# Two convolution layers recast: 128x32 column tiles, each output phase reading at its own shift

**Profiler page.** How to read it: one execution, slowest core, us unless ns; L and a number is a source line. 1 busy time by engine, 2 the same in 40 slices (tenths; PEclk the granted TensorE clock), 3 DMA queues, 4 the chain that set the end, 5 groups by cost and what they waited for, 6 DMA issues and landing times.

```text
span 2722.0 us, 166526 instructions
## 1 busy us (share of the span) xinstructions
PE 2535.7 (93%) x73594; PEld 1550.5 (57%) x73594; DVE 1957.7 (72%) x3518; ACT 1608.3 (59%) x2903; POOL 276.4 (10%) x188
## 2 busy tenths in 40 slices
PE   4998899999999999999999999999989799997959
PEld 2554456566666667666666765665556355443524
DVE  6766677877777776777777676767856776887874
ACT  3665567677777777777777776766667312120300
POOL 0100021201010000010010000003200032121020
PEclk9999999999999999999999999999999899998979
DMA  6999989999999999999999999986879010001204
GB/s 203 255 252 252 241 237 302 292 238 221 260 257 264 261 256 234 220 249 254 267 267 256 239 234 233 225 207 177 199 171 247 31 59 1 0 1 47 85 24 170
DMA packets 143786, 536.68 MB, mean 197 GB/s; under 512 B 16065, under 2 KB 16865, under 8 KB 142305
## 3 DMA queue, kind: packets, MB, share of 16 engines
q1 hardware_dynamic: 143712, 535.67, 74.5%
HBM read 467.83 MB, written 67.77 MB: 197 GB/s over the span
## 4 chain that ended last, share of the span: by engine, by line
PE 80%; DVE 8%; DMA 6%; issue 3%; ACT 1%; SPq 1%; POOL 1%; DVEq 0%; ACTq 0%
PE pc L1393 23%; PE pc L1378 17%; PE py L1422 8%; PE pc L1493 8%; PE pn L1409 7%; PE pw L1409 5%; DMA patch<-planes_d 4%; PE pc L1576 3%; PE pc L1611 2%; PE pn L1380 2%; PE pw L1380 2%; DMA X<-xt 1%; DVE X L1180 1%; DVE bst L858 1%; DVE mhl L981 1%
## 5 line engine op out<-in xcount | busy, mean ns | idle before, releaser
L1393 PE MATMUL pc<-patch,fwx 64*32 64x512 f16 x24576 | 867.7, 383 | 59.5 <-issue 27.8
L973 DVE TENSOR_TENSOR sqr<-sqr,sqi 128x512 f32<-128x512 f32 x768 | 485.3, 687 | 489.9 <-ACT sqi L754 467.1
L1378 PE MATMUL pc<-patch,fwx 64*32 64x512 f16 x12288 | 727.3, 378 | 4.3 <-DMA patch<-planes_x 2.6
L981 DVE TENSOR_TENSOR mhl<-mag,mhl 128x512 f16<-128x512 f32 x768 | 623.6, 812 | 26.3
L1393 PEld LDWEIGHTS pc<-patch,fwx 64*32 64x32 f16 x24576 | 447.0, 92 | 315.3 <-issue 94.3
L1378 PEld LDWEIGHTS pc<-patch,fwx 64*32 64x32 f16 x12288 | 403.0, 92 | 237.1 <-issue 51.9
L762 ACT ACTIVATE mag<-sqr 128x512 f32<-128x512 f32 x768 | 458.1, 631 | 27.4 <-DVE sqr L973 27.3
L1409 PE MATMUL pn<-patch,fwx 64*32 64x512 f16 x6144 | 443.5, 386 | 6.9 <-issue 6.9
L1409 PE MATMUL pw<-patch,fwx 64*32 64x512 f16 x6144 | 443.9, 386 | 4.7 <-issue 4.7
L1380 PE MATMUL pn<-patch,fwx 64*32 64x512 f16 x6144 | 389.5, 380 | 0.2 <-issue 0.2
L1380 PE MATMUL pw<-patch,fwx 64*32 64x512 f16 x6144 | 386.9, 377 | 0.0
(11 more groups left out here) (199 smaller groups left out, 2618.2 us busy)
## 6 DMA issues: line engine op xcount, KB each, us to landing
patch<-planes_d SPq DMA_DIRECT2D x512, 545.0 KB, 6.8
patch<-planes_x SPq DMA_DIRECT2D x256, 545.0 KB, 7.5
planes_d<-HL SPq DMA_DIRECT2D x12, 714.0 KB, 9.3
HL<-basis SPq DMA_DIRECT2D x32, 256.0 KB, 2.6
out<-X SPq DMA_DIRECT2D x32, 256.0 KB, 2.1
X<-xt SPq DMA_DIRECT2D x24, 256.0 KB, 11.7
wload<-ibasis SPq DMA_DIRECT2D x6, 1024.0 KB, 8.8
planes_d<-HL SPq DMA_DIRECT2D x16, 374.0 KB, 7.7
```

The costliest lines, as they stand in the source:

```text
L973: nc.vector.tensor_tensor(sqr[:, p, :], sqr[:, p, :], sqi[:, p, :], ALU.add).then_inc(power_done, 1)
L981: ins = nc.vector.tensor_tensor(mhl[:, par, 1, ORDER[i], :], mag[:, ORDER[i], :], mhl[:, par, 0, ORDER[i], :], ALU.subtract)
L1378: nc.tensor.matmul(quadrant(re_bank[ri], half, img), fwx[rows, buf, wt, 4 + 2 * kt + ri, :], moving, start=first, stop=kt == wt == 1)
L1393: last = nc.tensor.matmul(quadrant(bank, half, img), fwx[64 * t:64 * t + 64, buf, wt, 2 * kt + ri, :], window(buf, img, t, half, h, 4 * kt ...
```

**Starting point.**

- median of 3 runs: 2715.88 us (2713.98 to 2725.08)
- the profiled execution: 2724.01 us, span 2722.0 us
- PE busy: 2535.7 us (93%)
- DVE busy: 1957.7 us (72%)
- ACT busy: 1608.3 us (59%)
- matmuls of line 1493 (layers 1 and 2): first start 2133.6 us, last start 2482.5 us

**Computes.**

```python
x = x + _L0_conv_ref(_gn(x), filters, w1, b1)  # 24 complex 15x15 filters, magnitude, 1x1 mix, normalise
x = x + _L1_conv_ref(_gn(x), weight)           # 5x5 convolution, 32 -> 32 channels, reflected border
x = x + _L2_conv_ref(_gn(x), w1, b1, w2, b2)   # 3x3 depthwise, kernels computed from the image's mean
x = x + _L3_conv_ref(_gn(x), weights1)         # Hartley transform, mix of 16x16 modes, inverse

def _gn(v, G=16, eps=1e-5):
    ...
    return ((g - m) / jnp.sqrt(s + eps)).reshape(v.shape)
```

**Patch.** Each slot's 128x128 matmul becomes four of 128x32, one for each output phase, each with its own window of `PH`, shifted by that phase's offset. The sums of all four phases then lie at the same place in PSUM: a job is eight tiles of 512 columns, and one operation on 128 partitions evicts a tile. In layer 2 the shift per phase brings six slots down to four. The statistics of an image for layer 2 are taken tile by tile as layer 1 evicts it. TensorE's loops over tiles are written out.

```diff
-K2 = 6
+K2 = 4
-TILES = {1: [(i, 7) for i in range(0, 63, 7)] + [(63, 2)],
-         2: [(i, 8) for i in range(0, 64, 8)] + [(64, 1)]}
+TILES = 8
...
                 if layer == 2:
-                    ve.wait_ge(tile_out, FREE + TILES_BEFORE[b + 1])
+                    ve.wait_ge(x2_stat, NCH * (b + 1))
+                    link(nc.vector.bn_aggr(mv[:, 0, :], out_stats(b).rearrange("p n s -> p (n s)")))
                 else:
...
-                batch_stats(b)
-                aggregate(mv, 1)
+                    batch_stats(b)
+                    aggregate(mv, 1)
                 moments_of(mv, 1)
...
-                    for ps, lo, hi, r, e in todo:
-                        last = nc.vector.scalar_tensor_tensor(xb[ps, lo:hi, :], acc[ps, r:r + hi - lo, e:e + WR],
-                                                              scale[ps], xb[ps, lo:hi, :], ALU.mult, ALU.add)
-                    last.then_inc(tile_out, 1)
-                    if layer == 2 and i >= 2:
-
-                        x3_stats(k, i - 2)
...
+                    xb = X[:, b * NPIX + i * CHUNK:b * NPIX + (i + 1) * CHUNK]
+                    nc.vector.scalar_tensor_tensor(xb, pc[:, i % 4, :], scale, xb, ALU.mult, ALU.add).then_inc(tile_out, 1)
+                    if i > 0:
+                        tile_stats(k, i - 1)
+
+            def out_stats(b):
+
+                return bstx[:, b * NCH:(b + 1) * NCH, :] if b < B - 1 else bst[:, NCH:2 * NCH, :]
+
+            def tile_stats(k, i):
+
+                layer, b = JOBS[k]
+                at = b * NPIX + i * CHUNK
+                ve.wait_ge(tile_out, FREE + TILES_BEFORE[k] + i + 1)
+                ins = nc.vector.bn_stats(out_stats(b)[:, i, :] if layer == 1 else bst[:, i, :], X[:, at:at + CHUNK])
+                if layer == 1:
+                    ins.then_inc(x2_stat, 1)
+                return ins
...
-                    for wt, h in ((hi, 0), (hi, 1), (lo, 0)):
-                        last = nc.tensor.matmul(to, wt, PH[:, k % 2, h, bass.ds(row + sy, rows), sx:sx + cols],
-                                                start=(mm == 0), stop=(mm == total - 1))
-                        mm += 1
+                nx, slots = (3, K1) if layer == 1 else (2, K2)
+                hi, lo = (lwh, lwl) if layer == 1 else (W2h[:, b % 2, :, :], W2l[:, b % 2, :, :])
+                for s in range(slots):
                     for wt, h in ((hi, 0), (hi, 1), (lo, 0)):
+                        for g in range(4):
+                            y, x = s // nx + g // 2, s % nx + g % 2
+                            last = nc.tensor.matmul(to[32 * g:32 * g + 32, :], wt[:, s, 32 * g:32 * g + 32],
+                                                    PH[:, k % 2, h, row + y:row + y + 8, x:x + WR],
+                                                    start=s == h == 0 and wt is hi, stop=s == slots - 1 and wt is lo)
                 last.then_inc(tile_done, 1)
...
-                with pe.Fori(0, n) as i:
-                    pe.wait_ge(tile_out, i + freed)
-                    window_sum(k, pc[:, bass.ds(i + at, 1), 0:rows * cols].rearrange("p o n -> p (o n)"),
-                               i * rows + first * rows, rows)
...
+                for i in range(first, first + n):
+
+
+                    if k or i >= 4:
+                        pe.wait_ge(tile_out, FREE + TILES_BEFORE[k] + i - 3)
+                    window_sum(k, pc[:, i % 4, :], i * 8)
...
-                leftover(k)
...
-                    dy = 2 * (s // 3) + q // 2 - (2 - a) + 1
-                    dx = 2 * (s % 3 - 1) + q % 2 - e + 1
+                    dy = 2 * (s // 2) + q // 2 - (2 - a) + 1
+                    dx = 2 * (s % 2) + q % 2 - (2 - e) + 1
```

More of the change, by code:

```diff
@@ L243, in area @@
             return buf[:, at:at + (r1 - r0) * ROW].rearrange("p (r h w) -> p r h w", h=2, w=PADW)[:, :, h, 3:3 + n]
-        def bank(i):
-            return pc[:, i % 4, :] if i < 8 else py[:, i - 8, :]
         def cc(name):
@@ L296, in build @@
         x1_stat = sem("x1_stat")
+        x2_stat = sem("x2_stat")
         mag_hi = sem("mag_hi")
@@ L378, in build @@
         JOBS = [(1, b) for b in range(B)] + [(2, b) for b in range(B)]
-        TILES_BEFORE = [sum(len(TILES[layer]) for layer, _ in JOBS[:k]) for k in range(2 * B + 1)]
+        TILES_BEFORE = [TILES * k for k in range(2 * B + 1)]
         def reflect(engine, rows, link):
@@ L1165, in evict @@
                 scale = lscale[:, 0:1] if layer == 1 else kscale[:, b:b + 1]
-                xb = X[:, b * NPIX:(b + 1) * NPIX].rearrange("p (r w) -> p r w", w=WR)
                 for i in range(i0, i1):
-                    w0, n = TILES[layer][i]
                     ve.wait_ge(tile_done, TILES_BEFORE[k] + i + 1)
[L1170 to L1178, removed]
-                    for ps, lo, hi, r, e in todo:
-                        last = nc.vector.scalar_tensor_tensor(xb[ps, lo:hi, :], acc[ps, r:r + hi - lo, e:e + WR],
-                                                              scale[ps], xb[ps, lo:hi, :], ALU.mult, ALU.add)
-                    last.then_inc(tile_out, 1)
-                    if layer == 2 and i >= 2:
-                        x3_stats(k, i - 2)
@@ L1194, in _ @@
             for k in range(2 * B):
-                tiles = len(TILES[JOBS[k][0]])
                 if k == 0:
@@ L1203, in _ @@
                     x1(3)
-                    evict(0, 4, tiles)
+                    evict(0, 4, TILES)
+                    tile_stats(0, NCH - 1)
                     continue
@@ L1218, in _ @@
                     filters(JOBS[k + 1][1])
-                evict(k, 5, tiles)
+                evict(k, 5, TILES)
+                last = tile_stats(k, NCH - 1)
                 if JOBS[k][0] == 2:
-                    link(x3_stats(k, NCH - 1))
+                    link(last)
                     link(nc.vector.bn_aggr(mv3[:, JOBS[k][1], :], bst[:, 0:NCH, :].rearrange("p n s -> p (n s)")))
@@ L1479, in _, with window_sum @@
             pe.wait_ge(lw_split, 1)
-            def window_sum(k, to, row, rows, done=True):
+            def window_sum(k, to, row):
                 layer, b = JOBS[k]
[L1484 to L1491, removed]
-                    for wt, h in ((hi, 0), (hi, 1), (lo, 0)):
-                        last = nc.tensor.matmul(to, wt, PH[:, k % 2, h, bass.ds(row + sy, rows), sx:sx + cols],
-                                                start=(mm == 0), stop=(mm == total - 1))
-                        mm += 1
+                nx, slots = (3, K1) if layer == 1 else (2, K2)
+                hi, lo = (lwh, lwl) if layer == 1 else (W2h[:, b % 2, :, :], W2l[:, b % 2, :, :])
+                for s in range(slots):
+                    for wt, h in ((hi, 0), (hi, 1), (lo, 0)):
+                        for g in range(4):
[3 more added lines that the diff above has]
+                                                    start=s == h == 0 and wt is hi, stop=s == slots - 1 and wt is lo)
                 last.then_inc(tile_done, 1)
@@ L1505, in tiles @@
                         pe.wait_ge(filters_ready, b + 1)
-                rows, cols = (7, WR + 1) if layer == 1 else (8, WR)
-                at = first % 4
-                freed = FREE + at + 1 + ((TILES_BEFORE[k - 1] + 4 if k else -6) if first < 4 else TILES_BEFORE[k])
-                with pe.Fori(0, n) as i:
-                    pe.wait_ge(tile_out, i + freed)
-                    window_sum(k, pc[:, bass.ds(i + at, 1), 0:rows * cols].rearrange("p o n -> p (o n)"),
-                               i * rows + first * rows, rows)
[L1515 to L1522, removed]
+                for i in range(first, first + n):
+                    if k or i >= 4:
+                        pe.wait_ge(tile_out, FREE + TILES_BEFORE[k] + i - 3)
+                    window_sum(k, pc[:, i % 4, :], i * 8)
             def hidden_sum(b):
```

**Outcome.** New time over old: 0.9852, so faster.

The changed kernel takes 2676.1 us (median of 4 runs, 2670.26 to 2685.83) against 2715.18 us before on the same chip (4 runs): ratio 0.9852, 95% interval 0.9814 to 0.9889, 39 us less. The profiled execution took 2685.83 us.

A forecast was written before the change was run, and what follows sets the result against it. The prediction took TensorE to bound layer 1 and VectorE layer 2. Layer 1 was to give -8 us and layer 2 -42 us, in sum -50 us, for 2666 us, range 2645 to 2700.

The forecast's parts named there:

- VectorE as the bound: Layer 2: VectorE sets 39.0 us an image, TensorE needs only 33 us; VectorE loses 6 us of evictions and 4.86 us of statistics.
- Four 128x32 tiles run side by side: Convolution matmuls in both layers: four 128x32 column tiles take the pace of one 512-column matmul, 0.22 us.
- Layer 2's sums: Layer 2 on TensorE: 12 x 8 x 0.22 = 21 us an image.
- Layer 1: Layer 1 on TensorE: 47.5 us an image, about 2 us less with the tenth tile's gaps gone, -8 us over four.
- What binds next: Layer 2: the next image's normalisation binds, about 24 us, 27 with half-clock starts; three steps and the last image give -42 us.
- Half-clock starts: Layer 2 on TensorE: half-clock starts after idling raise an image from about 24 us to 27 us.
- The strongest rival: Instruction supply: 4992 straight-code matmul and weight-load pairs at 70 ns instead of 55 add 75 us, 2741 us; slower 0.08.

**Why the prediction was right, and where it was off.**

The forecast was 2666 us, 50 us less than before, within 2645 to 2700 us; the kernel takes 2676.1 us, 39 us less.

**The main cause: in layer 2 both engines that stood at the limit lost work in the same change.** VectorE lost one of two evictions a tile (scaling the sums and adding them to `X`) and the statistics of the next image; TensorE lost two of the six slots, the window positions that it sums for each tile. With VectorE's work put back alone layer 2 takes 128.6 us and the kernel 2693.25 us; with TensorE's alone 137.9 us and 2700.51 us; with both 144.4 us and 2709.74 us, against 108.4 us and 2676.1 us in the changed kernel. As ratios to the kernel before these are 0.9929, 0.9934 and 0.9991, against 0.9852; the first two hardly differ, so what each part is worth is read from layer 2's times. Read from the slow side, lighter VectorE work alone saves 6.5 us in layer 2 (144.4 to 137.9), lighter TensorE work alone 15.8 us (to 128.6), and both together 36.0 us: whichever is left heavy holds the image at its own pace, 38.0 us for VectorE, about 35 us for TensorE (six slots a tile, two of them summed twice). What the evictions and the statistics are worth apart was not run. The prediction had named VectorE as the bound with 39.0 us an image, had put TensorE at 33 us behind it, and had taken work off both; that was right. In the old trace the statistics of successive images start 39.3 and 39.0 us apart (2339.57, 2378.83 and 2417.84 us). The prediction took the whole of such a step for VectorE's own work, which it is not: 1.9 to 3.7 us of it before, and 5.0 to 7.2 us of the 38.0 us, are one VectorE operation waiting for GpSimd, as told below.

**Four 128x32 tiles run side by side at the pace of one 512-column matmul.** Forecast 0.22 us for each round of four, measured 5.97 us / 27 = 0.22 us; in the kernel before, one 512-column matmul of layer 2 took 31.45 us / 144 = 0.22 us. The prediction read the pace off the 15x15 convolution of layer 0 in the old trace, where 301 matmuls on 64x32 tiles took 8.00 us, 27 ns each. The Trainium skill, page "TensorEngine Tiling (Array Packing)", section "Key Properties", says that tiles operate independently and can load weights and multiply in parallel. The trace agrees, at 0.22 us for a round of four. Layer 2's sums are 21 us an image as forecast (eight tiles of 2.63 us).

**Layer 1 was mis-sized: -8 us forecast, -3 us measured.** The forecast took 49 us an image before and 47.5 us after, and added a further half microsecond or so for gaps at the short tenth tile; in the old trace TensorE works through that tile without a gap. From one image's statistics to the next's layer 1 took 49.17 us before (2246.44 to 2295.61 us) and takes 48.06 us, 1.1 us less. Up to the first of these statistics, where the layer starts behind other work and partly below full clock both before and after, it gained next to nothing (64.0 and 63.8 us from its first window matmul). In the last 50 us of the layer TensorE's granted clock was 0.97 after the change where it was 1.00 before, about 0.03 x 50 = 1.5 us by estimate, which the forecast had not counted:

```profile
2286.00:2337.00 51.00, 51.00 (x291) 27.43 (x290) 38.42 (x77) 7.70 (x3) 9.29 (x5) 1.00 0.00 1
```

```profile
2287.00:2337.00 50.00, 50.00 (x847) 35.39 (x842) 15.01 (x40) 7.70 (x3) 9.31 (x5) 0.97 0.01 2
```

The first line is of the kernel before, the second of the kernel after: the stretch, its length, the busy time of PE, PEld, DVE, ACT and POOL with their instructions, then the granted clock (1.00 is full).

**What binds next was named one step too early: 27 us an image forecast, 28.2 to 29.5 us measured, and layer 2 gave 37 us instead of 42.** The prediction let TensorE wait for the next image's normalisation, ready about 24 us after an image starts. That time was right: GpSimd's subtraction, which ends the normalisation, finished 24.8 us after the second image began (2364.75 to 2389.58 us). But TensorE waits for the filters that VectorE builds for the next image, 4.4 us later (2393.95 us). The filter build was ready to go on at 2383.76 us, yet its scaling of nine columns (128x9), 0.23 us when alone, was held until the subtraction ended at 2389.58 us: it took 5.84 us, and only then came the twelve operations behind it. The prediction had the normalisation alone on this path and did not count the filter build; as they run, the end of the build stands in a row behind the normalisation. With the subtraction cut to a quarter of its rows (layer 2's sums are then others) the hold fell to 0.40 us, TensorE's waits fell from 10.4 us to none, layer 2 to 94.1 us and the kernel to 2660.29 us. That run also shortens the normalisation itself, so it is the price of the hold and the subtraction together; a kernel that keeps the whole subtraction and escapes the hold was not tried. The changed kernel's trace speaks for the hold as the larger part: in all three waits the subtraction had ended 1.0 to 1.4 us before TensorE ran out of work, so the subtraction alone would not have stopped it there (in the first wait the clearing of the border behind it ended 0.7 us after).

**Which VectorE operations are held.** Written as an operation with two inputs in SBUF, the scaling was held just as long (5.84 us) and the time stayed (2678.51 us). An operation with one input in SBUF and one in PSUM ran during the subtraction (0.17 us), and so did one-input operations on one column (0.16 us). The Trainium skill, page "SBUF — State Buffer", section "Who interferes with whom", says that VectorE and GpSimd share one port pair as an exclusive lock, which VectorE needs for two SBUF inputs or a double-rate form, and not for a single SBUF input otherwise. The two-input form that was held and the PSUM operation that ran agree with it; for the one-input form it fits if that form reads at double rate, and no run here shows at what rate the nine columns were read. In the kernel before, that form once took 0.75 us beside a GpSimd `MEMSET`, which only writes: it ended at 2316.74 us, the `MEMSET` at 2316.72 us.

**Half-clock starts came, but not after every wait.** Windows of the changed kernel, around the first wait for the filters and then behind the second and the third (the number after POOL's busy time is the granted clock):

```profile
2351.00:2358.00 7.00, 7.00 (x113) 4.72 (x113) 5.96 (x7) 1.34 (x1) 5.58 (x1) 1.00 0.01 2
2358.00:2364.50 6.50, 3.23 (x60) 1.58 (x52) 6.08 (x14) 0.00 (x0) 3.73 (x5) 1.00 0.00 0
2364.50:2368.50 4.00, 3.75 (x44) 2.16 (x48) 4.00 (x7) 0.00 (x0) 0.00 (x0) 0.63 0.01 4
...
2366.50:2367.50 1.00, 1.00 (x16) 0.55 (x12) 1.00 (x2) 0.00 (x0) 0.00 (x0) 0.50 0.06 16
...
2394.20:2401.00 6.80, 6.79 (x116) 4.02 (x120) 6.66 (x15) 0.00 (x0) 0.00 (x0) 1.00 0.01 2
...
2424.00:2426.00 2.00, 2.00 (x24) 0.97 (x20) 2.00 (x5) 0.00 (x0) 0.00 (x0) 0.50 0.00 0
```

Behind the first and the third wait TensorE ran a stretch at 0.50, the lower of its two levels; behind the second, idle for 3.27 us, it stayed at 1.00. It also fell to 0.50 in layer 1's last image (2318 to 2321 us) with no idle time before it, after 18 one-column matmuls. Which restarts are slow stays open. With the subtraction cut to a quarter there were no waits and the clock was 1.00 all through layer 2. Layer 2 then lost 14.3 us where the waits alone were 10.4 us: TensorE was busy 94.30 us for the sums that had taken it 98.15 us, and the clock, 0.97 against 1.00, makes about 0.03 x 98 = 2.9 us of these 3.9 us by estimate.

**The strongest rival did not come.** Instruction supply was to add 75 us if a matmul and its weight load in straight code took 70 ns, a figure that no row had shown. They took 5.97 us / 108 = 55 ns, and TensorE's idle time of no visible cause before window matmuls was 1.0 us in both layers together.

**What to carry to other kernels.**

Where two engines stand within a fifth of each other, price a change that lightens both as a whole: here each half alone saved 6.5 and 15.8 us of layer 2 and both together 36.0 us. Name the next bound by following each chain to its last operation, and check whether two chains on VectorE and GpSimd can really run at once; a nine-column operation that ends whenever a neighbour's 4096-column one ends is the sign that they cannot, and it stands in the trace before the change too (up to 3.7 us). An engine's busy time can hold such waits: VectorE's did. Column tiles that fill the array in parallel (here four of 128x32 with 512 columns) let every part read its own window at no cost in pace, so that one aligned eviction replaces several shifted ones.

**What the runs showed of the hardware that was not expected.**

A VectorE operation on 128x9 took 0.23 us alone and 5.8 to 6.3 us in the changed kernel, where GpSimd's 7.44 us subtraction had started 1.2 to 1.6 us before it; it was held as long when written with two inputs, and took 0.39 to 0.55 us when that subtraction was shortened to 2.00 us. With more VectorE work in front of it, it took 5.0 to 7.2 us. Each time it ended within 0.2 us of the subtraction's end.

In layer 2 the whole subtraction always took 7.44 us, so there the delay fell on VectorE alone. In layer 1 it once started behind a VectorE addition with two 128x4096 inputs in SBUF, and then took 8.36 us (VectorE, then GpSimd, in the changed kernel):

```profile
2169.67 4.42 DVE L1101 TENSOR_TENSOR X<-X,wload 128x4096 f32<-128x4096 f32 x1
```

```profile
2173.03 8.36 POOL L675 TENSOR_TENSOR PH<-t,PH 128x4096 f16<-128x4096 f32 x1 [208.62 <-ACT t L818]
```

The addition ran on for 1.06 us beside the subtraction, which was 0.92 us longer than its 7.44 us. The kernel before shows the same (8.37 us), so the delay seems to fall on whichever engine starts second; no run was made to test that.

And 4992 matmuls with as many weight loads ran from straight code at 55 ns a pair, with 1.0 us of idle time that nothing in the profile explains.
